# Half of an output projection moved between the heads of the last batch, and a convolution that reads its input from PSUM

## What was changed

Two parts, in three places.

The output projection (both cross attentions) becomes a class of its own. The last batch's loop over heads now also makes the products of the first token tile for head groups 0 to 3 (16 products, 48 matmuls), two products for each head. For that four weight groups are split ahead instead of two, the rows of batches 0 to 3 are loaded and split in that loop, the probabilities' copy out of PSUM moves from DVE to ACT, and the last batch's outputs are stored in two halves. Rows are loaded in four transfers of 1 MB in place of sixteen of 256 KB, into the buffers of the keys and values. The following stage has 144 matmuls left.

```diff
-        kp = [ps(f"{tag}_kp{i}", [P, COLS]) for i in range(2)]
+        kp = proj.out
...
-            for g in range(proj.ahead):
-                proj.load(sp, g)
+            for g in range(2):
+                proj.load_weights(sp, g)
+            sp.wait_ge(s_ready, (B - 1) * KVH)
+            proj.load_rows(sp, 0, 0)
             store(B // 2, 0)
-            store(B // 2, 1)
+            for g in range(2, EARLY):
+                proj.load_weights(sp, g)
+            sp.wait_ge(o_done, (B - 1) * KVH + EARLY)
+            sp.dma_start(o_dram[B - 1][:, 0:EARLY, :], ocur[:, 1, 0:EARLY]).then_inc(o_out[1], 16)
+            for par in range(2):
+                sp.wait_ge(o_out[par], 16 * (B // 2))
+            proj.load_rows(sp, 0, 1)
+            for g in range(EARLY, EARLY + 2):
+                proj.load_weights(sp, g)
+            sp.wait_ge(o_done, B * KVH)
+            sp.dma_start(o_dram[B - 1][:, EARLY:KVH, :], ocur[:, 1, EARLY:KVH]).then_inc(o_out[1], 16)
...
+            def last_probs(j):
+                act.wait_ge(ptp_ready, last + j + 1)
+                if with_latents:
+                    act.activation(pTlat[0:Q, j % 2, :], lat_last, ACT.Copy)
+                act.activation(pT[:, j % 2, :], ptp[:], ACT.Copy).then_inc(pT_done, 1)
+
             over_batches(act, run)
             for j in range(KVH):
-                exps((B - 1) * KVH + j, j % 2)
+                if j:
+                    last_probs(j - 1)
+                exps(last + j, j % 2)
                 if j == 0:
 
                     act.wait_ge(k_ready, B * CHUNKS * 2)
                     act.wait_ge(v_ready, B * CHUNKS * 2)
-                for at in range(j * proj.ahead * DC // KVH, (j + 1) * proj.ahead * DC // KVH):
-                    proj.split_chunk_hi(act, at)
+                if j < EARLY:
+                    proj.rows_hi(act, j, 0)
+                for at in range(PER * j, PER * (j + 1)):
+                    proj.weight_hi(act, at)
+            last_probs(KVH - 1)
...
-            last = (B - 1) * KVH
             for j in range(KVH):
                 row_max(last + j, j % 2)
                 if j == 0:
                     outputs(last - 1, 0, KVH - 1)
-                else:
-                    probs(last + j - 1, (j - 1) % 2, lat_last)
+                elif j >= 2:
+                    outputs(last + j - 2, 1, j - 2)
+                if 1 <= j <= EARLY:
+                    proj.rows_lo(dve, j - 1, 0)
                 normalise(last + j, j % 2)
-                if j >= 2:
-                    outputs(last + j - 2, 1, j - 2)
-            probs(last + KVH - 1, (KVH - 1) % 2, lat_last)
             outputs(last + KVH - 2, 1, KVH - 2)
...
-            for g in range(proj.ahead):
-                proj.split_lo(pool, g)
+            for at in range(PER * KVH):
+                proj.weight_lo(pool, at)
...
+            def early_product(at):
+                if at == 0:
+                    pe.wait_ge(khat_done, B * CHUNKS * 2)
+                proj.product(pe, at // DC, 0, at % DC)
+
             pe.wait_ge(q_in[1], B // 2 * 16 * Q_LOADS)
             pe.wait_ge(kT_done, B * CHUNKS * 2)
             scores(last, 0, 1)
@@ -900,9 +927,14 @@
             for j in range(KVH):
                 if j + 1 < KVH:
                     scores(last + j + 1, j + 1, 1, split=False)
+                if j:
+                    early_product(PER * (j - 1))
                 turn_probs(last + j, j % 2, lat_last)
                 if j:
+                    early_product(PER * (j - 1) + 1)
                     weigh(last + j - 1, (j - 1) % 2, j - 1, 1)
+            for at in range(PER * (KVH - 1), PER * KVH):
+                early_product(at)
...
+class OutProjection:
...
+        self.rows = {(0, 0): rows("rows00", keys[0][0]), (0, 1): rows("rows01", vals[0][1]),
+                     (1, 0): rows("rows10", vals[1][0]), (1, 1): rows("rows11", vals[1][1])}
+        self.oh = {(0, 0): heads("oh00", keys[0][1]), (0, 1): heads("oh01", keys[1][0]),
+                   (1, 0): heads("oh10", keys[0][0]), (1, 1): heads("oh11", vals[0][0])}
+        self.ol = {(0, 0): heads("ol00", vals[0][0]), (0, 1): heads("ol01", keys[1][1]),
+                   (1, 0): heads("ol10", keys[0][1]), (1, 1): heads("ol11", vals[0][1])}
...
+def stage_out_projection(c, proj):
+    EARLY = proj.EARLY
     with ExitStack() as st:
-        acc.open(st)
         block = st.enter_context(c.nc.Block())
         @block.sync
         def _(sp):
-            acc.sync(sp)
+            proj.load_rows(sp, 1, 0)
+            for par in range(2):
+                sp.wait_ge(proj.o_out[par], 16 * (B // 2 + par))
+            proj.load_rows(sp, 1, 1)
+            for g in range(EARLY + 2, KVH):
+                proj.load_weights(sp, g)
         @block.scalar
         def _(act):
-            acc.scalar(act)
+            for g in range(EARLY):
+                proj.rows_hi(act, g, 1)
+            for g in range(EARLY, KVH):
+                for k in range(DC):
+                    proj.weight_hi(act, g * DC + k)
+                for t in range(TT):
+                    proj.rows_hi(act, g, t)
         @block.vector
         def _(dve):
-            acc.vector(dve)
+            for g in range(EARLY):
+                proj.rows_lo(dve, g, 1)
+            dve.wait_ge(proj.ol_done, TT * EARLY)
+            for g in range(EARLY, KVH):
+                for k in range(DC):
+                    proj.weight_lo(dve, g * DC + k)
+                for t in range(TT):
+                    proj.rows_lo(dve, g, t)
+            dve.wait_ge(proj.used, KVH)
+            for t in range(TT):
+                dve.tensor_tensor(c.x[:, t, :], c.x[:, t, :], proj.out[t][:], ALU.add).then_inc(proj.summed, 1)
+            dve.wait_ge(proj.summed, TT)
         @block.tensor
         def _(pe):
-            acc.tensor(pe)
+            for g in range(KVH):
+                for t in range(1 if g < EARLY else 0, TT):
+                    for k in range(DC):
+                        last = proj.product(pe, g, t, k)
+                last.then_inc(proj.used, 1)
...
```

```diff
+            for dst, src in early_small:
+                sp.dma_start(dst[:], src).then_inc(conv_in, 16)
             for g in range(1, groups):
                 sp.dma_start(raw[:, g], win_dram[g]).then_inc(w_in[g], 16)
-                if g == 1:
-                    for dst, src in small:
-                        sp.dma_start(dst[:], src).then_inc(small_in, 16)
+            for dst, src in late_small:
+                sp.dma_start(dst[:], src).then_inc(small_in, 16)
+            sp.wait_ge(bcT_done, 1)
+            sp.dma_start(bc_dram, bcT[:]).then_inc(bc_out, 16)
+            sp.wait_ge(small_in, 16 * len(late_small))
...
+            def tap0(m):
+                act.wait_ge(pj_ready, m + 1)
+                if m == 0:
+                    act.wait_ge(conv_in, 16 * len(early_small))
+                if m >= 2:
+                    act.wait_ge(u_done, m - 1)
+                for k in range(2):
+                    ch, cols = 2 * m + k, slice(k * TOK, (k + 1) * TOK)
+                    last = act.activation(acc[:, m % 2, cols], pj[m % 4][:, cols], ACT.Identity,
+                                          scale=conv_w[:, ch, MK - 1:MK], bias=conv_b[:, ch:ch + 1])
+                last.then_inc(acc0_done, 1)
+
             def activate(m):
-                act.wait_ge(conv_done, (2 * MK - 1) * (m + 1))
                 act.wait_ge(acc_done, m + 1)
                 act.activation(u[:, 2 * m:2 * m + 2, :].rearrange("p c n -> p (c n)"), acc[:, m % 2],
-                               ACT.Silu).then_inc(out_done, 1)
+                               ACT.Silu).then_inc(u_done, 1)
+
+            def gate(m):
+                act.wait_ge(pj_ready, m + 1)
+                act.activation(sg[:, 2 * m - MC:2 * m - MC + 2, :].rearrange("p c n -> p (c n)"), pj[m % 4][:],
+                               ACT.Silu).then_inc(sg_done, 1)
 
             make_hi(1)
-            for m in range(pairs):
-                if 1 <= m < groups - 1:
-                    make_hi(m + 1)
-                act.wait_ge(pj_ready, m + 1)
-                if m >= pairs // 2:
-                    act.activation(sg[:, 2 * m - MC:2 * m - MC + 2, :].rearrange("p c n -> p (c n)"), pj[m % 4][:],
-                                   ACT.Silu).then_inc(out_done, 1)
-                    continue
-                if m >= 2:
-                    act.wait_ge(acc_done, m - 1)
-                act.activation(ux[:, m % 2], pj[m % 4][:], ACT.Copy).then_inc(ux_done, 1)
-                if m:
-                    activate(m - 1)
-                if m == pairs // 2 - 1:
-                    activate(m)
+            tap0(0)
+            make_hi(2)
+            tap0(1)
+            activate(0)
+            tap0(2)
+            make_hi(3)
+            activate(1)
+            tap0(3)
+            activate(2)
+            gate(half_pairs)
+            activate(3)
+            gate(half_pairs + 1)
```

(158 more changed lines are left out.)

224 lines of the change are left out of this document (143 added, 81 removed).

## What the kernel has to compute

```python
x = x + _L0_xattn_ref(_layernorm(x), ctx_4096, mask, ...)   # 32 heads, 8 kv heads, 512 keys, with mask
x = x + _L0_attn_ref(...); x = x + _L0_ffn_ref(...)
x = x + _L1_xattn_ref(_layernorm(x), ctx_4096, ...)         # keys: context and the 32 latents
x = x + _L1_attn_ref(_layernorm(x), ...)                    # state space, below
x = x + _L1_ffn_ref(...)

# cross attention, at its end
probs = softmax(scores); out = einsum('bhqk,bhkd->bhqd', probs, v)
return out.reshape(b, q, H * HD) @ Wo                       # (256 x 4096) @ (4096 x 512)

# state space
u, gate = split(hidden_states @ W_in.T)                     # 1024 channels each
u = silu(causal_conv(u, conv_w, 4 taps) + conv_b)
dt, Bm, Cm = split(u @ Wx.T); dt, Bm, Cm = _rmsnorm each
delta = softplus(dt @ Wdt.T + dt_bias)
state = exp(delta * A) * state + (delta * u) * Bm; y = sum(state * Cm)   # scan over 32 steps
y = (y + u * D_param) * silu(gate); return y @ W_out.T
```

## Where the time went without the edit

| what | value |
|---|---|
| median of three runs | 1743.61 us |
| the profiled execution's own time | 1745.53 us |
| its span in the trace | 1743.8 us |
| PE busy | 1563.4 us (90%) |
| DVE busy | 941.4 us (54%) |
| ACT busy | 731.5 us (42%) |
| POOL busy | 604.7 us (35%) |
| DMA, mean over the span | 81 GB/s |

### Its profile

One profiled execution on the slowest core, in us unless ns is written; L12 is line 12 of the kernel. 1 busy time (PEld: TensorE's weight loads), 2 busy tenths in 40 slices (PEclk: granted clock), 3 DMA queues, 4 the chain that ended last, 5 costly groups with the idle time before them and its releaser, 6 DMA issues. The chain is left out here.

```text
span 1743.8 us, 23597 instructions
## 1 busy us (share of the span) xinstructions
PE 1563.4 (90%) x8286; PEld 1309.6 (75%) x8286; DVE 941.4 (54%) x1648; ACT 731.5 (42%) x1419; POOL 604.7 (35%) x578
## 2 busy tenths in 40 slices
PE   7899999999999796698999999999999989755678
PEld 5678888888888575687778888888878877644557
DVE  6625555555555666438524444545444565647972
ACT  6434444444444353337434343434333435335532
POOL 2224443443443300022233334333334330226952
PEclk9999999999999998798999999999999999866798
DMA  8400101100111073419331122031121207341002
GB/s 289 151 31 19 43 19 37 42 28 26 42 36 55 31 235 132 172 38 329 101 103 37 42 52 69 12 80 54 25 69 51 66 25 241 109 196 53 19 7 77
DMA packets 99941, 141.56 MB, mean 81 GB/s; under 512 B 20512, under 2 KB 64704, under 8 KB 95760
## 3 DMA queue, kind: packets, MB, share of 16 engines
q1 hardware_dynamic: 99856, 140.43, 25.2%
HBM read 118.88 MB, written 29.88 MB: 85 GB/s over the span
## 5 line engine op out<-in xcount | busy, mean ns | idle before, releaser
L67 PE MATMUL x_c_kp<-x_w_hi,x_ct_hi 128*128 128x512 f32 x512 | 209.1, 408 | 10.6 <-POOL x_ct_lo L765 7.2
L67 PE MATMUL x_c_vp<-x_w_hi,x_ct_hi 128*128 128x512 f32 x512 | 211.3, 413 | 2.0 <-ACT x_c_vv L620 2.0
L771 POOL TENSOR_TENSOR x_c_krr<-x_c_kms,minus_half 128x4 f32<-128x4 f32 x128 | 128.9, 1007 | 214.6 <-DVE x_c_kms L678 214.6
L69 PE MATMUL x_c_kp<-x_w_hi,x_ct_lo 128*128 128x512 f32 x512 | 201.8, 394 | 0.0
L68 PE MATMUL x_c_kp<-x_w_lo,x_ct_hi 128*128 128x512 f32 x512 | 201.2, 393 | 0.0
L69 PE MATMUL x_c_vp<-x_w_hi,x_ct_lo 128*128 128x512 f32 x512 | 200.5, 392 | 0.0
L68 PE MATMUL x_c_vp<-x_w_lo,x_ct_hi 128*128 128x512 f32 x512 | 200.2, 391 | 0.0
L620 ACT ACTIVATE x_c_vv<-x_c_vp 128x512 f32<-128x512 f32 x128 | 76.6, 599 | 289.8 <-PE x_c_vp L69 289.8
L765 POOL TENSOR_TENSOR x_ct_lo<-x_ct_raw,x_ct_hi 128x512 fp32r<-128x512 f32 x62 | 79.5, 1282 | 288.2 <-ACT x_ct_hi L606 288.2
L611 ACT ACTIVATE x_c_ksq<-x_c_kp 128x512 f32<-128x512 f32 x128 | 76.5, 598 | 201.2 <-PE x_c_kp L69 201.2
L776 POOL TENSOR_TENSOR x_c_k_lo<-x_c_kT,x_c_k_hi 128x512 fp32r<-128x512 f32 x114 | 147.1, 1291 | 0.0
(11 more groups left out here) (307 smaller groups left out, 3535.5 us busy)
## 6 DMA issues: line engine op xcount, KB each, us to landing
x_ct_raw<-ctxT SPq DMA_DIRECT2D x64, 256.0 KB, 2.8
x_o_raw<-wo SPq DMA_DIRECT2D x64, 256.0 KB, 6.0
x_q_raw<-wq SPq DMA_DIRECT2D x14, 1024.0 KB, 7.3
x_q_raw<-wkv SPq DMA_DIRECT2D x8, 1024.0 KB, 7.8
q_scratch<-x_ocur SPq DMA_DIRECT2D x32, 256.0 KB, 2.8
x_c_qcur<-q_scratch SPq DMA_DIRECT2D x16, 512.0 KB, 4.3
o_scratch<-x_ocur SPq DMA_DIRECT2D x16, 512.0 KB, 3.0
x_o_oraw<-o_scratch SPq DMA_DIRECT2D x32, 256.0 KB, 3.6
```

What stands on the lines that cost most here:

```text
L67: pe.matmul(out, a_hi, b_hi, start=first, stop=False)
L69: return pe.matmul(out, a_lo, b_hi, start=False, stop=last)
L771: pool.tensor_tensor(krr[:, j, :], kms[:, j, :], c.minus_half[:, 0:GRP], ALU.pow).then_inc(krr_done, 1)
```

## Expected

The prediction looked to three seams: PE's idle time in both layers' last heads, the wait before the projection, and the scan's first piece. Gains of 11, 6 and 6 us make 23: 1743.6 - 23 = 1720.6; predicted 1720, 8 in 10 between 1706 and 1733.

## Timing with the edit

Faster: a run takes 1.1% less time than it did.

The changed kernel takes 1721.89 us (median of four runs, 1720.06 to 1726.64) against 1741.52 us for the kernel before in the same comparison (1737.41 to 1746.68): ratio 0.989, 95% interval 0.9854 to 0.9926. It is faster by 1.1%, 19.6 us by the medians; the two traces differ by 24.8 us (1743.8 against 1719.0), of which 23.8 lie in three stretches.

What follows compares the result with a forecast made beforehand.

Steps and rivals of the forecast that it cites:

- DVE no longer waits 4.28 us for the constants: State-space block: DVE's wait of 4.28 us for the constants goes, part of a 6 us gain there.
- The first scan piece 8 us earlier, of which 2 go back: Start of the scan: first piece about 8 us earlier in the block, 2 lost to softplus steps between first pieces.
- The product with Wx hides only in part: State-space block: this 7.06 us product and its norms move behind the gate's projections but wait for the last convolution.
- In layer 0 the heads absorb 5 us and grow by 6 or 7, in layer 1 by 11: Last batch's heads, both cross attentions: 11.9 us of moved PE work partly fills layer 0's idle PE, lengthens layer 1 about 11.
- The wait before the first product falls to 2.5 us: Output projection, both layers: wait for last store and load back, 6.22 and 5.56 us, falls to some 2.5.
- The way to a slower time: Last heads: early products queued on PE lengthen each of 16 chains by over 3 us, about 1750 us; slower: 0.04.

## Afterwards

### Why the prediction was right, and where its terms were not

The forecast was 1720 us; measured were 1721.89, within the range. That the time came out so close is in part luck: the forecast gain was 23 us and the measured one 19.6, from a kernel before that took 1741.52 us here and not 1743.6, and the 23 us were added up from errors that cancel. The output projection was given 17 us and the state-space block 6; the runs showed 4 to 10 and 11 to 14.

- **The main cause of the gain is that the convolution reads PSUM.** Before, DVE's later taps had both inputs in SBUF, its first taps ran SBUF to SBUF, and one of each stood still while POOL made a subtraction of 4.6 us: one tap took 4.68 us against a median of 0.469, one first tap 4.24 against 0.407. Worked out from the medians, that is 8.0 of the 11.4 us by which the convolution became shorter; the tap that moved to ACT is some 2.9. With the input in PSUM no later tap took over 0.48 us. With the taps put back to a copy in SBUF and all else as changed, the kernel took 1737.5 us against 1721.9; with the kernel before changed in nothing but where the taps read from (the copy that they then do not need is gone), it took 1734.8 against 1742.7. The prediction counted one tap less on DVE and the constants' wait, and put the two holds at nothing. The Trainium skill, "SBUF — State Buffer", section "Who interferes with whom", says that a DVE instruction with two SBUF inputs contends with a GpSimd (POOL) instruction that reads SBUF, as does one in a two-port mode. The traces agree for two inputs: such a tap took 4.68 us beside POOL's 4.68, and with one input in PSUM 0.45 to 0.48 in 24 of 24. In which mode the first taps ran, which have one input, no run shows.
- **"DVE no longer waits 4.28 us for the constants": half of it came.** That wait is gone, but DVE then waits 3.22 us for ACT's half of the weights, and the convolution starts 2.3 us earlier behind the layer norm.
- **"The first scan piece 8 us earlier, of which 2 go back": wrong piece.** It started 23.5 us earlier and 9.6 went back. The gate is the scan's second piece. Its factor dA, the exponential of delta * A, comes from ACT, which waits for 256 KB of W_out at the end of a queue with 4 MB of broadcasts and 5.4 MB of matrices ahead; the rows took 21.8 us to land before and 21.7 after. The change gained because it issues that sequence 17.2 us sooner. With only these rows moved ahead of the matrices they landed in 10.1 us, DVE's wait fell from 18.0 to 5.1 us and the kernel to 1713.6 us. The Trainium skill, "DMA: Bandwidth & Descriptors", section "Queues, rings and completion order", says that each DMA engine consumes a queue's descriptors in order; the run agrees. The softplus steps behind the second piece cost 3.4 us and not 2. They ran beside POOL's multiplication of 2.70 us; that this is why was not tested.
- **"The product with Wx hides only in part": right, with one effect left out.** It is shorter by 3.4 us because of the clock. Before, PE was granted 0.50 (1.2 GHz) for it, after 2.9 us without a matmul, and it took 7.06 us; after, straight behind the projections, 1.00 (2.4 GHz) and 3.68 us.
- **"In layer 0 the heads absorb 5 us and grow by 6 or 7, in layer 1 by 11": the term of the projection that failed.** They grew by 11.1 and 13.5 us, and in layer 0 absorbed nothing. POOL's two subtractions of 1.27 us per head now start with DVE's normalisation, SBUF to SBUF, which went from 0.49 to 1.5 us (the median in layer 0) on the chain from head to head. With POOL held back until that instruction is done, the heads grew by 5.7 and 9.5 us, and the kernel took 1717.1 us. The stretch from the last batch's keys to the sum into the residual fell by 6.8 us more in layer 0 and 2.6 in layer 1; by the traces it is then 11.5 to 13.1 us and some 6 us shorter than in kernels with the projection of before, where the prediction had 11 and 6. It had left out this hold and little else.
- **"The wait before the first product falls to 2.5 us": right.** It was 2.63 and 2.62 us, from 6.22 and 5.56.
- **The way to a slower time** (each head's chain over 3 us longer) did not come: in layer 0 a head took 3.7 to 4.8 us in place of 2.9 to 3.1.

### What to carry to other kernels

When one instruction in a row of equal ones takes many times the median, look at what POOL did in that moment: here an instruction of DVE between SBUF and SBUF beside one of POOL took as long as POOL's (4.68 us in place of 0.47), and reading PSUM directly, or letting POOL wait until the critical instruction was done, took that away. When work ahead of a stage becomes shorter, follow the stage's second and third step as well as its first, and look at which small transfer at the end of a queue they wait for. Here a gain that only moved the start of a queue was worth what the last small transfer in it gained, and moving that transfer forward was worth another 8 us.

### What was not expected of the hardware

- A first tap from PSUM takes longer by itself (0.540 us against 0.407 from SBUF), and yet the convolution from PSUM, all four taps on DVE, took 14.3 us in place of 22.5 beside the same subtractions of POOL.
- The instruction that was held took as long as POOL's: 4.68 us beside 4.68, 4.24 beside 4.53, and 4.84 beside 4.6. With POOL's two subtractions of 1.27 us back to back, the DVE instruction got in between them: it took 1.50 us and ended at 592.47, POOL's second subtraction at 593.61.
- The clock of the product with Wx, 32 matmuls of 64 columns, differed with what PE did before it. After 2.9 us without a matmul it was granted 0.50, after 2.1 us (the changed projection ahead of the state-space block of before) 0.52, and 0.50 also after 13.7 us in which PE was busy for 7.1 (the taps put back to SBUF); straight behind other matmuls, and after a pause of 0.9 us with only the convolution moved to PSUM, it was granted 1.00.
